# Gram products on two halves of the array, diagonal blocks read back from DRAM, and twelve more lookups turned into one-hot products

**Profile.** How to read it: one execution, slowest core, us unless ns; L and a number is a source line. 1 busy time by engine, 2 the same in 40 slices (tenths; PEclk the granted TensorE clock), 3 DMA queues, 4 the chain that set the end, 5 groups by cost and what they waited for, 6 DMA issues and landing times.

```text
span 267.6 us, 3691 instructions
## 1 busy us (share of the span) xinstructions
PE 228.8 (85%) x1306; PEld 196.1 (73%) x1306; DVE 181.8 (68%) x225; ACT 165.8 (62%) x260; POOL 137.2 (51%) x130
## 2 busy tenths in 40 slices
PE   1873457977948999999899999998999999879996
PEld 1853444755736788998777889876788998669994
DVE  3499958689824989767769985776988659552200
ACT  6922034564638889426998963389898157799122
POOL 4778778787777887787778778750000000000000
PEclk9996756899995999999999999999999999999999
DMA  6996000021121001111220021212001010210000
GB/s 185 272 369 210 6 10 7 5 30 19 21 31 23 12 5 21 18 18 19 28 35 9 8 29 11 27 15 32 8 0 23 4 25 0 33 19 0 2 0 0
DMA packets 25713, 10.63 MB, mean 40 GB/s; under 512 B 21880, under 2 KB 24536, under 8 KB 25487
## 3 DMA queue, kind: packets, MB, share of 16 engines
q1 hardware_dynamic: 21663, 9.36, 14.4%
q0 software_dynamic: 4032, 1.04, 4.3%
HBM read 7.82 MB, written 0.00 MB: 29 GB/s over the span
## 4 chain that ended last, share of the span: by engine, by line
POOL 51%; PE 23%; issue 15%; ACT 7%; DMA 2%; DVE 1%; POOLq 0%; ACTq 0%
POOL emb L350 51%; PE gz_ps L478 7%; ACT gram_sb L657 3%; PE x_ps L446 2%; PE x_ps L447 2%; PE x_ps L448 2%; PE sel_ps L427 1%; ACT prod_hi L657 1%; PE gz_ps L468 1%; ACT embT L657 1%; PE gz_ps L470 1%; PE gz_ps L469 1%; DMA emb<-tbl_dram,ids_sb 1%; DMA ids_sb<-ids_dram 1%; PE sel_ps L641 1%
## 5 line engine op out<-in xcount | busy, mean ns | idle before, releaser
L350 POOL DMA_INDIRECT emb<-tbl_dram,ids_sb x126 | 137.0, 1088 | 40.9 <-issue 38.1
L827 DVE TENSOR_TENSOR prod_lo<-prod,prod_hi 128x1024 fp32r<-128x1024 f32 x48 | 58.6, 1221 | 24.0 <-ACT prod_hi L657 23.6
L657 ACT ACTIVATE prod_hi<-prod 128x1024 fp32r<-128x1024 f32 x64 | 60.4, 946 | 17.4 <-DVE prod L853 16.6
L853 DVE TENSOR_TENSOR prod<-sel_ps,base_sb 128x1024 f32<-128x1024 f32 x48 | 58.4, 1219 | 9.8 <-PE sel_ps L427 7.6
L446 PE MATMUL x_ps<-prod_hi,w_hi 128*128 128x512 f32 x96 | 40.2, 419 | 5.0 <-DVE prod_lo L827 3.4
L657 ACT ACTIVATE gram_sb<-gz_ps 128x320 f32<-128x320 f32 x64 | 42.5, 772 | 2.6 <-PE gz_ps L470 2.6
L478 PEld LDWEIGHTS gz_ps<-gram_sb,w_sb 128*128 128x128 f32 x312 | 37.1, 192 | 2.7 <-ACT gram_sb L657 1.7
L447 PE MATMUL x_ps<-prod_lo,w_hi 128*128 128x512 f32 x96 | 38.8, 404 | 0.0
L448 PE MATMUL x_ps<-prod_hi,w_lo 128*128 128x512 f32 x96 | 38.3, 399 | 0.0
L478 PE MATMUL gz_ps<-gram_sb,w_sb 128*128 128x128 f32 x312 | 37.7, 276 | 0.5 <-ACT gram_sb L657 0.5
L427 PE MATMUL sel_ps<-embT,sel_r 78*128 78x512 f32 x96 | 33.2, 430 | 2.2 <-ACT embT L657 1.1
(11 more groups left out here) (120 smaller groups left out, 313.8 us busy)
## 6 DMA issues: line engine op xcount, KB each, us to landing
w_sb<-w_dram SPq DMA_DIRECT2D x1, 2496.0 KB, 15.9
e_diag<-e_rows SPq DMA_DIRECT2D x128, 19.5 KB
emb<-tbl_dram,ids_sb POOLq DMA_INDIRECT x126, 2.4
wt_sb<-wt_dram SPq DMA_DIRECT2D x2, 512.0 KB, 16.7
gram_sb<-tables_a_dram SPq DMA_DIRECT2D x1, 640.0 KB, 4.7
gram_sb<-tables_b_dram SPq DMA_DIRECT2D x1, 640.0 KB, 7.1
prod<-w0a_dram SPq DMA_DIRECT2D x1, 448.0 KB
prod<-w0b_dram SPq DMA_DIRECT2D x1, 448.0 KB
```

The costliest lines, as they stand in the source:

```text
L350: pool.indirect_dma_start(emb[:, tile, f * D:(f + 1) * D], None, tables[f], bass.IndirectOffsetOnAxis(ap=ids_sb[:, tile * F + f:tile * F + ...
L657: return nc.scalar.activation(o, i, ACT.Copy)
L827: return nc.vector.tensor_tensor(o, whole, hi, ALU.subtract)
L853: nc.vector.tensor_tensor(prod[:, s, :, :], sel_ps[s % 2][:, :, :], base, ALU.mult).then_inc(mult_done, 1)
```

**Timings so far.**

| | before |
|---|---|
| time, median of 3 runs | 268.52 us (267.01 to 269.11) |
| profiled execution, own time | 269.44 us |
| its span | 267.6 us |
| PE (TensorE) busy | 228.8 us (85%), 1306 matmuls |
| DVE (VectorE) busy | 181.8 us (68%) |
| ACT (ScalarE) busy | 165.8 us (62%) |
| POOL (GpSimd) busy | 137.2 us (51%), 126 lookups |
| chain that ended last | POOL 51%, PE 23%, issue 15%, ACT 7% |

**Computes.**

```python
e = stack([tbl_f[ids[:, f]] for f in range(39)], axis=1)          # 512 x 39 x 16
x = e; outs = []
for W in (W0, W1):                                                # 128 x 39*39, 128 x 128*39
    inter = (x[:, :, None, :] * e[:, None, :, :]).reshape(B, -1, 16)
    x = einsum('bid,hi->bhd', inter, W)                           # 512 x 128 x 16
    outs.append(x.sum(axis=-1))
h = concatenate(outs + [dense_ctx], axis=1)                       # 512 x 272
h = maximum(h @ W_top1 + b_top1, 0)
h = maximum(h @ W_top2 + b_top2, 0)
y = h @ W_top3
```

**Change tried.**

- The one-hot pieces of the later tiles grow from 4 fields for each of tiles 1 to 3 to 10, 10 and 4 (24 pieces, in three batches of 8). Their one-hot matrices are made by ScalarE in two passes (|place - mark|, then relu(1 - x)), and no longer by VectorE. GpSimd looks up the rest, 114 in place of 126.
- `emb_split` is laid out sample by number by field, with a column of ones. The synchronous engine's queue stores it to DRAM once a tile and reads the diagonal blocks of `e_diag` back from there, in place of a transpose on TensorE, a copy on ScalarE (`emb_rows`, `e_rows`) and a copy between partitions.
- `e_diag` has blocks for 4 samples in each half of the partitions, and a Gram product of 128 rows and 320 columns becomes two of 64 rows and 160 columns, one for each half of the rows, into two banks. ScalarE takes 640 columns at a time in place of 320.
- In the prologue the dense part of the tower moves behind the start of tile 0, the copy of the selectors moves from VectorE to ScalarE, and three matmuls whose result nothing reads are added (`keep_busy`).

```diff
-LATE = 4
+LATE = [SMALL, NA, NA, 4]
+LATER = [(t, f) for t in range(1, TILES) for f in range(LATE[t])]
+BATCH = 8
+BATCHES = [LATER[i:i + BATCH] for i in range(0, len(LATER), BATCH)]
...
-    return range(max(first, SMALL if tile == 0 else LATE), end)
+    return range(max(first, LATE[tile]), end)
...
+        e_dram = nc.dram_tensor("e_dram", (TILES, P, D, SPLIT), F32, kind="Internal")
-        emb_split = sb("emb_split", [P, SPLIT, D])
-        embT = sb("embT", [SPLIT, P, D], F32R)
+        emb_split = sb("emb_split", [P, D, SPLIT])
+        embT = sb("embT", [SPLIT, P // HB, D, HB], F32R)
-        e_diag = [sb(f"e_diag{i}", [P, NG, 2, GB, GF], F32R) for i in range(COLS)]
+        e_diag = [sb(f"e_diag{i}", [P, NG, HB, 2 * GF], F32R) for i in range(COLS)]
...
             def diagonals(tile):
-                for c in range(-1 if tile > 0 else 0, 0 if tile == TILES else COLS - 1):
-                    sp.wait_ge(t_free, t_count(tile, ("tr", c)))
-                    for g in range(GB):
-                        rows = slice(g * D, (g + 1) * D)
-                        sp.dma_start(e_diag[c % COLS][rows, :, :, g, 0:F].bitcast(F32),
-                                     e_rows[rows, c % 2, :, :].rearrange("p n (s f) -> p n s f", s=2),
-                                     ).then_inc(diag_in[c % COLS], 16)
+                sp.wait_ge(emb_lo_done, count(tile, PARTS, PARTS))
+                sp.dma_start(e_dram[tile, :, :, :], emb_split[:, :, :]).then_inc(emb_stored, 16)
+                sp.wait_ge(emb_stored, 16 * (tile + 1))
+                if tile == 0:
+                    sp.wait_ge(diag_zero, COLS)
+                for c in range(COLS):
+                    if tile > 0:
+                        sp.wait_ge(g_done, count(tile, 2 * COLS, 2 * (c - COLS + 1)))
+                    for i in range(GB):
+                        half, k = divmod(i, HB)
+                        sample = tile * P + c * CB + i
+                        to = e_diag[c][slice(half * 64 + k, half * 64 + 64, HB), :, k, 0:SPLIT].bitcast(F32)
+                        rows = bass.AP(e_dram, sample * D * SPLIT, [[SPLIT, D], [GB * D * SPLIT, NG], [1, SPLIT]])
+                        sp.dma_start(to, rows).then_inc(diag_in[c], 16)
...
-            def emb_rows(tile, c):
-                t_turn(tile, ("tr", c))
-                for g in range(NG):
-                    b0 = (c % COLS) * CB + g * GB
-                    mm = nc.tensor.transpose(
-                        t_ps[:, g * SPLIT:(g + 1) * SPLIT],
-                        samples(b0, GB).bitcast(F32),
-                        ident_sb[0:SPLIT, 0:SPLIT])
-                mm.then_inc(t_full, 1)
...
-            def gram(tile, c, g):
+            def gram(tile, c, h):
...
-                o = gz_ps[g % 2][:, 0:GB * GF]
-                nc.tensor.matmul(o, x1T_hi[:, c % COLS, g, :], e_hi, start=True, stop=False)
-                nc.tensor.matmul(o, x1T_hi[:, c % COLS, g, :], e_lo, start=False, stop=False)
-                nc.tensor.matmul(o, x1T_lo[:, c % COLS, g, :], e_hi, start=False, stop=True).then_inc(g_done, 1)
+                for g in range(2 * h, 2 * h + 2):
+                    outs = [gz_pair[:, a, g % 2 * HB * GF:(g % 2 + 1) * HB * GF].rearrange("p (b f) -> p b f", f=GF)
+                            for a in range(2)]
+                    for a in range(2):
+                        rows = slice(64 * a, 64 * a + 64)
+                        nc.tensor.matmul(outs[a], x1T_hi[rows, c % COLS, g, :], e_diag[c % COLS][rows, g, :, 0:GF],
+                                         start=True, stop=False)
+                    for a in range(2):
+                        rows = slice(64 * a, 64 * a + 64)
+                        nc.tensor.matmul(outs[a], x1T_hi[rows, c % COLS, g, :],
+                                         e_diag[c % COLS][rows, g, :, GF:2 * GF], start=False, stop=False)
+                    for a in range(2):
+                        rows = slice(64 * a, 64 * a + 64)
+                        mm = nc.tensor.matmul(outs[a], x1T_lo[rows, c % COLS, g, :],
+                                              e_diag[c % COLS][rows, g, :, 0:GF], start=False, stop=True)
+                mm.then_inc(g_done, 1)
...
+            def keep_busy(times, n):
+                for _ in range(times):
+                    nc.tensor.matmul(sel_ps[1][:, 0, 0:n], small_a[0:KEYS_A, 0:P], small_a[0:KEYS_A, 0:n],
+                                     start=True, stop=True)
             small_first()
-            small_later()
-            pe.wait_ge(picked_done, 4 + TILES - 1)
-            pe.wait_ge(consts_in, 6 * 16)
+            spread_batch(0)
+            spread_batch(1)
+            find_batch(0)
+            spread_batch(2)
+            find_batch(1)
+            find_batch(2)
+            keep_busy(2, 512)
+            pe.wait_ge(picked_done, 4 + len(BATCHES))
+            pe.wait_ge(consts_in, 3 * 16)
             do_tile(0)
...
-            def take_emb_rows(tile, c):
-                act.wait_ge(t_full, t_count(tile, ("tr", c)))
-                if tile > 0 or c > 1:
-                    act.wait_ge(diag_in[(c - 2) % COLS], count(tile, 16 * GB, 0 if c <= 1 else 16 * GB))
-                copy(e_rows[:, c % 2, :, :].rearrange("p n f -> p (n f)"), t_ps[:, 0:NG * SPLIT]).then_inc(t_free, 1)
...
-            def take_gram(tile, c, g):
+            def take_gram(tile, c, h):
...
-                copy(gram_sb[:, :, b0:b0 + GB].rearrange("p j b -> p b j"),
-                     gz_ps[g % 2][:, 0:GB * GF].rearrange("p (b j) -> p b j", b=GB)).then_inc(g_taken, 1)
+                copy(gram_sb[:, :, b0:b0 + 2 * GB].rearrange("p j (a b) -> p a b j", a=2),
+                     gz_pair[:, :, 0:GB * GF].rearrange("p a (b j) -> p a b j", j=GF)).then_inc(g_taken, 1)
...
+            def hot_batch(i):
+                n = len(BATCHES[i]) * P
+                source = sel_ps[i > 0][0:KEYS_A, :, :].rearrange("k a n -> k (a n)")
+                act.wait_ge(spread_done, 3 + i)
+                if i > 0:
+                    act.wait_ge(hot_later_done, i)
+                nc.scalar.activation(apart[:, 0:n], source[:, 0:n], ACT.Abs,
+                                     bias=marks_sb[0:KEYS_A, MARKS - 2:MARKS - 1]).then_inc(apart_done, 1)
+                act.wait_ge(apart_done, i + 1)
+                nc.scalar.activation(hot_l[i][:, 0:n], apart[:, 0:n], ACT.Relu, scale=-1.0,
+                                     bias=marks_sb[0:KEYS_A, MARKS - 1:MARKS]).then_inc(hot_later_done, 1)
```

More of the change, by code:

```diff
@@ L21 @@
 GF = F + 1
+HB = GB // 2
 CHUNKS = 6
@@ L47 @@
 ROWS_IN_B = 80
+MARKS = 2 + SPAN_B + 2
 def base_fields():
@@ L85, in t_uses, with pieces, gathered @@
 def t_uses(first):
-    uses = [("emb", 0), ("base", 0)] if first else [("tr", -1), ("emb", 0), ("base", 0), ("xT", -2)]
+    uses = [("emb", 0), ("base", 0)] if first else [("emb", 0), ("base", 0), ("xT", -2)]
     for c in range(COLS - 1):
-        uses += [("base", c + 1)] + ([] if first and c == 0 else [("xT", c - 1)]) + [("tr", c)]
+        uses += [("base", c + 1)] + ([] if first and c == 0 else [("xT", c - 1)])
     return uses
-T_FIRST, T_LATER, T_END = t_uses(True), t_uses(False), [("tr", -1), ("xT", -2), ("xT", -1)]
+def pieces(batch):
+    out = []
+    for k, (t, f) in enumerate(batch):
+        if out and out[-1][0] == t:
+            out[-1][3] += 1
+        else:
+            out.append([t, f, k, 1])
+    return out
+def gathered(tile):
+    if tile == 0:
+        return 4
+    ends = [t for batch in BATCHES for t, _, _, _ in pieces(batch)]
+    return 4 + len(ends) - ends[::-1].index(tile)
+T_FIRST, T_LATER, T_END = t_uses(True), t_uses(False), [("xT", -2), ("xT", -1)]
 BEGIN = -5
@@ L377, in transpose_emb @@
                     pe.wait_ge(emb_lo_done, count(tile, PARTS, PARTS))
-                if q < 2 and tile > 0:
-                    pe.wait_ge(g_taken, count(tile, SLOTS, -3 * NG - 1 + q))
+                    if tile > 0:
+                        pe.wait_ge(g_taken, count(tile, 2 * COLS, 2 - 2 * COLS))
                 if q == 2:
@@ L452, in main @@
                 mm.then_inc(main_done, 1)
-            def gram(tile, c, g):
-                if g == 0:
-                    if c != -3:
-                        pe.wait_ge(t_free, t_count(tile, ("xT", c)))
+            def gram(tile, c, h):
+                if h == 0:
+                    pe.wait_ge(t_free, t_count(tile - 1, ("xT", 1)) if c == -3 else t_count(tile, ("xT", c)))
                     pe.wait_ge(diag_in[c % COLS], count(tile, 16 * GB, 16 * GB if c >= 0 else 0))
-                if tile > 0 or g > 1:
-                    pe.wait_ge(g_taken, count(tile, SLOTS, NG * c + g - 1))
-                if tile > 0 and (c, g) == (0, 1):
+                if tile > 0 or h > 0:
+                    pe.wait_ge(g_taken, count(tile, 2 * COLS, 2 * c + h))
+                if tile > 0 and (c, h) == (0, 0):
@@ L472, in layer2 @@
+                mm.then_inc(g_done, 1)
             def layer2(tile, j0, j1):
```

(132 more changed lines are left out.)

152 lines of the change are left out of this document (75 added, 77 removed).

**After the run.** Change in run time: +8.9%.

| | before | changed |
|---|---|---|
| time, median | 268.07 us | 292.9 us (289.01 to 293.88) |
| ratio to before | | 1.089 (95% interval 1.079 to 1.099) |
| profiled execution, own time; span | 269.44; 267.6 us | 289.01; 287.1 us |
| first product on VectorE starts | 40.97 us | 52.85 us |
| from there to the start of the last product | 189.0 us | 189.6 us |

The account below looks back on a forecast made before the run. Two nearly level chains were taken to bound the kernel: GpSimd's lookups and TensorE, both shortened. Last lookup landing at 163 us plus 83.5 behind it gives a span of 246.5; some 1.5 more makes 248 us, range 241 to 256.

Parts of the forecast that it names:

- The saving of 20 us: Whole kernel: forecast 248 us against 268.07 before; faster by over 1% was given 0.93.
- The last lookup lands 16.7 us earlier, and all of that counts: GpSimd: 114 lookups in place of 126, one every 1.39 us; the last lands at 163 us in place of 179.7.
- A tile will need about 43 us, since TensorE is full for 46.1 of 48 and halved columns save 3.5: TensorE, per tile: halved columns save 3.5 us, dropped row transposes about 1 us; tile 3 is ready when its lookups land.
- the term of 3.5 us: TensorE's Gram products, 7 us per tile at one every 0.145 us: side-by-side halves halve the streamed columns, saving 3.5 us.
- The longer prologue may take 2 to 4 us: Ahead of tile 0: three batches of pieces through ScalarE, TensorE and VectorE add 2 to 4 us, partly hidden behind lookups.
- What stands behind the last lookup stays, less the saving of one tile: After the last lookup: layer 2 (8.7 us) and tower stay; Gram saving counts once, 87.9 becomes about 83.5 us.
- The strongest way to a slower end: Each tile's DRAM round trip returns too late; Gram products wait over 6 us per tile: about 275 us; slower given 0.03.
- The fallback for halves that don't overlap: Gram products: halves don't overlap and short products cost a fixed start; tile 3 comes near 167 us, the end near 254.

**Why the prediction was wrong.**

The forecast was 248 us (241 to 256), with a 3% chance of slower; the kernel took 292.9 against 268.07. The saving of 20 us didn't come, and two costs that the sum didn't have made the kernel slower. **The larger one is the load of the selectors.** A column of ones added to the split embeddings made the selectors a matrix of 79 rows in place of 78, and its load took 24.9 us; ScalarE, in program order, made none of the later one-hot matrices until it had landed, and tile 0 began 11.9 us late. Loaded in parts of 64 and 15 rows, the same bytes landed in about 9 us and the time fell by 11.2 us to 281.7; a 79th row of zeros in the kernel before cost it 5.9. **The second is the handing over of the two Gram banks** (the two parts of TensorE's result memory that the Gram products are written to). Products on two halves fill both banks at once, so that the next block waits until ScalarE has read both; before, one bank was filled while the other was read. Put into the kernel before without halves, this alone took 276.5 us against 267.9 (+8.6); with the halves it took 277.9 (+9.9). 11.2 and 9.9 are 21 of the 25 us, though they were measured in different kernels and needn't add up.

Step by step:

- *The last lookup lands 16.7 us earlier, and all of that counts.* The last one started at 163.4 us in place of 177.4, but tile 3 wasn't split until 190.4, and its split waited for no lookup. This step also took the wait of before for more than it was: there tile 3's split had waited 0.28 us for the last lookup, so that next to nothing was to be had from it unless the tiles ahead got shorter too. ScalarE's 12.5 us of waiting for lookups stood further ahead, 7.4 in the prologue and 4.6 at the end of tile 0. In the kernel before with 79 rows of selectors the lookups were all but waited out: tile 0 took 42.3 us in place of 47.8, but tiles 1 and 2 still took 48.7 each against 49.2 and 49.0. Behind tile 0, lookups were worth half a microsecond per tile at most.
- *A tile will need about 43 us, since TensorE is full for 46.1 of 48 and halved columns save 3.5.* This step failed most plainly: tiles 1 and 2 of the changed kernel took 49.8 us each. That TensorE was full was read rightly; the term of 3.5 us was mis-sized, and the Gram products got longer, not shorter. The eight blocks of a tile, each from the start of the product ahead to the start of the product behind, took 10.4 us of TensorE's time against 8.9 before. A pair of 64x160 products starts every 0.11 us where one of 128x320 started every 0.145, so that a block takes 0.83 us against 0.88. It starts 0.09 us late, because the array changes its shape: 0.32 us after the product ahead, also with the halves alone in the kernel before, and 0.23 with products on the whole array, also where these had 160 columns. And at two of the eight blocks TensorE waits 0.5 us for ScalarE to read the banks. With Gram products of 128 rows and 160 columns (half of the columns left out, no change of shape) the blocks took 9.2 us, and a tile 48.4 to 48.5: even so the waits for the banks and the start of a short product left little to save.
- *The longer prologue may take 2 to 4 us.* With the selectors in two loads the first product on VectorE came at 43.2 us against 41.0. The size was right for what it named; the load of 79 rows, which made it 11.9, was not in the sum.
- *What stands behind the last lookup stays, less the saving of one tile.* Layer 2 and the tower did stay, 21.0 us. But the stretch between last product and layer 2 of the last tile grew from 16.6 to 23.7 us. The granted clock was at 1.2 GHz for 13.6 us of it; matmuls without a use at two places where TensorE waited 1.7 us kept it at 2.4 GHz, and the tail, from the start of the last product to the end, fell from 44.7 to 40.5 us (37.6 before). The cause of the other 2.9 us isn't shown. The handing over alone also made a tail of 40.8, but there the clock was lower for a while too (mean 0.79 over 8 us).
- *The strongest way to a slower end, that the DRAM round trip makes the Gram products wait:* slower it was, but not so. A store landed in 2.9 us, and no Gram product waited for a read-back.
- The fallback for halves that don't overlap gave 254 us. It priced the columns again, and not the two banks.

On the half arrays the Trainium skill, TensorEngine Tiling (Array Packing), Key Properties, says that changing the tiling mode drains TensorE; the trace agrees, with 0.32 us from the product ahead to a block's first pair, against 0.23 between products of one shape. On the load, the Trainium skill, DMA: Bandwidth & Descriptors, section "Why a DMA increments its semaphore by 16 and not by 1", says that a transfer runs on the largest number of engines up to 16 that divides its slowest dimension. By that rule 79 rows use one engine, 78 use 13, and 64 and 15 rows use 16 and 15; the landings, 24.9 us for 79 rows and 9 us for 64 and 15, agree, though the number of engines itself was not read from a trace.

Left open: of the 3.8 us between the changed kernel with its selectors in two loads (281.7) and the kernel before with halves alone (277.9), 2.2 are the start, and in the profiles tile 0 is 2.1 us longer and tiles 1 and 2 are 0.8 us shorter each; the chain also shows the dense part of the tower (ScalarE 1.14 us, VectorE 1.19 us) now inside tile 0. This wasn't tried by itself. Nor were halves with a second pair of banks, which alone would price the change of shape apart.

**What to carry to other kernels.**

A product with half the columns saves what the distance between two starts gets shorter, and not half: read that distance in a trace, and add what a block waits at its entry. Before pricing work that ends earlier, read how long its reader had waited for it. When a layout grows by one row, time every load of it anew, and look which engine stands in program order behind it. Before a result is spread over both banks of a pair, count what reading one while filling the other was worth.

**What the runs showed of the hardware.**

- One more row can make a load much slower: 316 KB as 79 rows landed 24.9 us after issue; as 64 and 15 rows, 8.7 to 9.2 us.
- Products of 64 rows on two halves ran side by side, but inside a block a pair started 0.11 us or more after the last, and single products of 128 rows and 160 columns mostly 0.11 us; 320 columns took 0.145. From 320 to 160 columns there was little to save.
- In the tail the clock fell to 1.2 GHz after waits of 1.7 us for VectorE at two places. The kernel before had waits of 1.3 and 1.4 us at the same places, and kept 2.4 GHz. The kernel before with the banks handed over in pairs had 1.6 and 1.8 us, and its clock averaged 0.79 over 8 us, where the changed kernel's averaged 0.58 over 13.6. So the length of these waits alone doesn't tell how long the clock stays down. Six matmuls whose result nothing reads kept 2.4 GHz in the changed kernel with its selectors in two loads, and gave back 4.2 us.
